# Attention scores contracted over 64 rows in two row halves, with four score banks and two job banks

**Profiler page.** One profiled execution on the slowest core, in us unless ns is written; L12 is line 12 of the kernel. 1 busy time (PEld: TensorE's weight loads), 2 busy tenths in 40 slices (PEclk: granted clock), 3 DMA queues, 4 the chain that ended last, 5 costly groups with the idle time before them and its releaser, 6 DMA issues.

```text
span 539.1 us, 10458 instructions
## 1 busy us (share of the span) xinstructions
PE 423.5 (79%) x2845; PEld 368.4 (68%) x2845; DVE 360.8 (67%) x1040; ACT 194.3 (36%) x488; POOL 185.1 (34%) x206
## 2 busy tenths in 40 slices
PE   6999999999999999999999674229898989990000
PEld 4566899897888988988889562129787878870000
DVE  3356376886886868868778545517777767780897
ACT  1023254342542534425525211015455445530133
POOL 5000000005032050140310504425777777774751
PEclk9689999999999999999999756559999999995555
DMA  6520241514514336045152201244665656622973
GB/s 159 148 70 2 49 138 29 140 41 127 158 54 123 107 101 176 14 120 156 41 153 70 79 19 58 72 129 148 188 186 176 184 174 182 187 64 90 327 252 111
DMA packets 63153, 64.70 MB, mean 120 GB/s; under 512 B 16697, under 2 KB 56982, under 8 KB 63131
## 3 DMA queue, kind: packets, MB, share of 16 engines
q1 hardware_dynamic: 55451, 47.56, 31.2%
q0 software_dynamic: 7680, 16.87, 8.8%
HBM read 35.94 MB, written 27.36 MB: 117 GB/s over the span
## 4 chain that ended last, share of the span: by engine, by line
PE 37%; DVE 25%; issue 15%; DMA 10%; POOL 9%; ACT 2%; SPq 1%; DVEq 1%; POOLq 1%
PE bank_o L646 8%; DMA parts<-qx,id_gate 8%; PE bank_m L597 6%; POOL parts L525 6%; PE bank_s L621 5%; PE bank_m L606 4%; PE bank_t L631 4%; DVE pb L997 3%; DVE mx L994 3%; POOL rows L514 3%; DVE att L1014 2%; PE bank_m L589 1%; PE bank_m L719 1%; DVE x_all L1290 1%; DVE qx L1264 1%
## 5 line engine op out<-in xcount | busy, mean ns | idle before, releaser
L514 POOL DMA_INDIRECT rows<-xs,slot x56 | 54.5, 973 | 273.4 <-DVE slot L1149 258.5
L525 POOL DMA_INDIRECT parts<-qx,id_gate x96 | 94.5, 985 | 43.2 <-issue 22.7
L646 PEld LDWEIGHTS bank_o<-vw,pt 128*128 128x128 f32 (+1 forms) x512 | 64.2, 195 | 10.7 <-issue 10.3
L621 PEld LDWEIGHTS bank_s<-kt,qx 128*128 128x128 f32 x512 | 67.9, 196 | 4.3 <-DMA qx<-qt 1.0
L646 PE MATMUL bank_o<-vw,pt 128*128 128x33 f32 (+1 forms) x512 | 66.7, 275 | 5.1 <-DVE att L1014 5.1
L621 PE MATMUL bank_s<-kt,qx 128*128 128x128 f32 (+1 forms) x512 | 68.6, 278 | 0.8 <-DMA qx<-qt 0.8
L833 ACT ACTIVATE pb<-pb 128x512 f32<-128x512 f32 (+1 forms) x64 | 36.9, 577 | 53.4 <-DVE pb L997 52.7
L841 ACT ACTIVATE pt<-bank_t 128x512 f32<-128x512 f32 (+1 forms) x64 | 37.9, 591 | 31.3 <-PE bank_t L631 30.8
L994 DVE TENSOR_REDUCE mx<-bank_s 128x4 f32<-128x512 f32 (+1 forms) x64 | 39.6, 618 | 12.3 <-PE bank_s L621 11.4
L1264 DVE TENSOR_SCALAR qx<-bank_m,id_gate 128x256 f32<-128x256 f32 x96 | 41.7, 476 | 3.5 <-PE bank_m L814 3.0
L997 DVE TENSOR_TENSOR pb<-bank_s,mx 128x512 f32<-128x512 f32 (+1 forms) x64 | 40.0, 625 | 3.7
(11 more groups left out here) (196 smaller groups left out, 765.5 us busy)
## 6 DMA issues: line engine op xcount, KB each, us to landing
qx<-parts SPq DMA_DIRECT2D x16, 512.0 KB, 4.6
xg<-rows SPq DMA_DIRECT2D x48, 129.0 KB
wqkv_sb<-rows SPq DMA_DIRECT2D x48, 129.0 KB
rows<-pad_rows SPq DMA_DIRECT2D x8, 516.0 KB, 7.2
keys_sb<-in_L_ffn_keys SPq DMA_DIRECT2D x16, 256.0 KB, 3.4
values_sb<-in_L_ffn_values SPq DMA_DIRECT2D x8, 512.0 KB, 6.2
xf<-in_x SPq DMA_DIRECT2D x8, 256.0 KB, 2.9
qx<-qt SPq DMA_DIRECT2D x64, 32.0 KB, 2.1
```

The source lines that it names most:

```text
L514: pool.indirect_dma_start(rows_dram, bass.IndirectOffsetOnAxis(ap=slot_of(b)[:, n:n + 1], axis=0), xs_of(b)[:, t, k, :], None).then_inc(sc ...
L525: pool.indirect_dma_start(parts_dram, bass.IndirectOffsetOnAxis(ap=id_gate[k][:, j, 0:1].bitcast(U32), axis=0), yb[k][:, j, :], None, boun ...
L621: last = pe.matmul(o[:, a * kw:a * kw + kw], qx[:, c * NQ + qb, 2 * a:2 * a + 2, :].rearrange("p h q -> p (h q)"), kt[:, c, k0:k0 + kw], s ...
L646: last = pe.matmul(bank_o[:, a * VC:a * VC + VC], pt[g % 2][0:kw, a * P:a * P + P], vw[0:kw, window, c * GP + a, :], start=True, stop=True)
```

**Starting point.**

- measured, median of 3: 540.71 us (538.83 to 541.98)
- profiled execution, span: 539.1 us
- TensorE matmuls busy: 423.5 us (79%)
- TensorE weight loads busy: 368.4 us (68%)
- VectorE busy: 360.8 us (67%)
- ScalarE busy: 194.3 us (36%)
- score matmuls (L621): 512 instructions, 68.6 us busy

**Task.**

```python
x = layernorm(x + attn(x))            # 16 heads of 16, causal window of 64
x = layernorm(x + xattn(x, ctx))      # one head of 256, 77 context rows, biases on q, k, v
x = layernorm(x + ffn(x))             # 32 experts of 128, top 4 by sigmoid gate

def attn(x):
    q, k, v = split_heads(x @ W_qkv)
    s = einsum('bhsd,bhtd->bhst', q, k) / sqrt(16) + window_mask
    return merge_heads(softmax(s) @ v) @ W_out
```

**Modification.** A score step now covers one block of 64 queries, that is two groups. Each matmul contracts 64 of the 128 partitions; the groups are no longer the two channel halves `c` but the two row halves `r` of the partitions, each with its own bank, and matmuls of the two halves alternate. There are four score banks instead of three, and the fourth probability buffer shares the room of a gather buffer of the experts' stage. Two job banks are left of three, so a job waits for the job two places ahead. VectorE does the rank step (`rows`) of the late batch ahead of softmax group 6 instead of behind it. The v pairs and the output heads are addressed to match the new groups.

```diff
-    SG = 3
+    SG = 4
+    HK = P // 2
...
+        xg0 = sb("xg0", [P, 2, ROW])
+        pb = [sb(f"pb{i}", [P, GP * P]) for i in range(SG - 1)] + [xg0[:].rearrange("p j r -> p (j r)")[:, 0:GP * P]]
...
-        bank_m = [ps(f"bank_m{i}") for i in range(3)]
+        bank_m = [ps(f"bank_m{i}") for i in range(2)]
...
-            last = JOBS[n - 3] if n >= 3 else JOBS[{0: 12, 1: 13, 2: 11}[n]]
-            count = b - LATE[last] + (1 if n >= 3 else 0)
+            last = JOBS[n - 2]
+            count = b - LATE[last] + (1 if n >= 2 else 0)
...
-            def score(b, g):
-                qb, c = g // DC, g % DC
+            def score(b, qb):
+
                 k0, kw = keys_of(qb)
-                n = b * NG + g
-                o = bank_s[g % SG]
-                w(pe, sub_done, n - before(g) + 1)
-                pe.matmul(o[:, 0:GP * kw], ident_bf[:], (mask0 if qb == 0 else mask)[:].rearrange("p a j -> p (a j)"),
-                          start=True, stop=False, skip_group_check=True)
-                for a in range(GP):
-                    if g == 0:
-                        pe.wait_ge(qx_in[a], b * 32 + 32)
-                    last = pe.matmul(o[:, a * kw:a * kw + kw], qx[:, c * NQ + qb, 2 * a:2 * a + 2, :].rearrange("p h q -> p (h q)"),
-                                     kt[:, c, k0:k0 + kw], start=False, stop=True, skip_group_check=True)
-                last.then_inc(s_ready, 1)
+                n = b * NG + 2 * qb
+                w(pe, sub_done, n - SG + 2)
+                for r in range(2):
+                    pe.matmul(bank_s[(2 * qb + r) % SG][:, 0:GP * kw], ident_bf[:],
+                              (mask0 if qb == 0 else mask)[:].rearrange("p a j -> p (a j)"),
+                              start=True, stop=False, skip_group_check=True)
+                for c in range(DC):
+                    for i in range(2):
+                        for r in range(2):
+                            a = 2 * r + i
+                            if qb == 0 and c == 0:
+                                pe.wait_ge(qx_in[a], b * 32 + 32)
+                            rows, at = slice(HK * r, HK * r + HK), (c * 2 + i) * kw
+                            last = pe.matmul(bank_s[(2 * qb + r) % SG][:, at:at + kw],
+                                             qx[rows, c * NQ + qb, 2 * a:2 * a + 2, :].rearrange("p h q -> p (h q)"),
+                                             kt[rows, c, k0:k0 + kw], start=False, stop=True, skip_group_check=True)
+                last.then_inc(s_ready, 2)
...
-                if front:
-                    score(b, 1)
...
                 if front:
-                    score(b, 2)
+                    score(b, 1)
                     turn_probs(b, 0)
...
                 for g in range(3, NG):
                     if front:
-                        score(b, g)
+                        if g % 2 == 0:
+                            score(b, g // 2)
                         turn_probs(b, g - 2)
                         attend(b, g - 3)
...
                 for g in range(3, NG):
+                    if late and g == 6:
+                        rows(t2)
                     if front:
                         soft_max(b, g)
                         normalise(b, g - 3)
...
-                    if late and g == 6:
-                        rows(t2)
```

More of the change, by code:

```diff
@@ L95, in decoder_layer @@
         vw = sb("vw", [P, 3, PAIRS, VC])
-        pb = [sb(f"pb{i}", [P, GP * P]) for i in range(SG)]
+        xg0 = sb("xg0", [P, 2, ROW])
+        pb = [sb(f"pb{i}", [P, GP * P]) for i in range(SG - 1)] + [xg0[:].rearrange("p j r -> p (j r)")[:, 0:GP * P]]
         pt = [sb(f"pt{i}", [P, GP * P]) for i in range(2)]
@@ L148, in decoder_layer @@
                 **{j: 2 for j in ("x2t", "lg", "rk")}}
-        job_bank = {j: bank_m[n % 3] for n, j in enumerate(JOBS)}
+        job_bank = {j: bank_m[n % 2] for n, j in enumerate(JOBS)}
         done = {j: sem("pe_" + j) for j in JOBS}
@@ L212, in slot_of @@
             return slot_last if isinstance(b, int) and b == B - 1 else slot
-        xg = [sb(f"xg{i}", [P, 2, ROW])[:] for i in range(2)] + [room(wqkv_sb, i * 2 * ROW, (2, ROW)) for i in range(2)]
+        xg = [xg0[:], sb("xg1", [P, 2, ROW])[:]] + [room(wqkv_sb, i * 2 * ROW, (2, ROW)) for i in range(2)]
         id_gate = [sb(f"id_gate{i}", [P, 2, 2]) for i in range(RING)]
@@ L306, in end, with heads_of @@
                 assert self.n == self.per, (self.n, self.per)
-        def before(g):
-            return {0: 2, 1: 2, 2: 5}.get(g, SG)
         def ctx_piece(i):
-            return bank_m[(i + 1) % 3]
+            return bank_m[i % 2]
+        def heads_of(t, r):
+            return t.rearrange("p (c a) v -> p c a v", c=DC)[:, :, 2 * r:2 * r + 2]
         def keys_of(qb):
@@ L556, in turn_context @@
                         n = h * HB + i
-                        pe.transpose(bank_s[1 + h][:, i * LK:i * LK + LK], ctx_sb[:, n, 0:P], ident[0:LK, 0:LK])
+                        pe.transpose(bank_s[2 + h][:, i * LK:i * LK + LK], ctx_sb[:, n, 0:P], ident[0:LK, 0:LK])
                         pe.transpose([bank_t, bank_o][h][0:TXT2, i * LK:i * LK + LK], ctx_sb[:, n, P:TXT], ident[0:LK, 0:LK])
                 for c in range(DC):
-                    o = bank_s[1][:, HB * LK + c * NE:HB * LK + c * NE + NE]
+                    o = bank_s[2][:, HB * LK + c * NE:HB * LK + c * NE + NE]
                     last = pe.transpose(o, sel_rows[:, c * P:c * P + P], ident[0:NE, 0:NE])
@@ L564, in make_context @@
             def make_context(i):
-                if i == 2:
+                if i == 0:
+                    pe.wait_ge(freed["k"], 1)
+                if i == 1:
                     pe.wait_ge(freed["v"], 1)
-                w(pe, ctx_added, i - 2)
+                w(pe, ctx_added, i - 1)
                 bank = ctx_piece(i)
@@ L634, in attend @@
             def attend(b, g):
-                qb, c = g // DC, g % DC
+                qb, r = g // 2, g % 2
                 kw = keys_of(qb)[1]
@@ L646, in attend @@
                     last = pe.matmul(bank_o[:, a * VC:a * VC + VC], pt[g % 2][0:kw, a * P:a * P + P],
-                                     vw[0:kw, window, c * GP + a, :], start=True, stop=True)
+                                     vw[0:kw, window, a // 2 * GP + 2 * r + a % 2, :], start=True, stop=True)
                 last.then_inc(pv_done, 1)
@@ L694, in round_ @@
                     make_context(0)
-                if front:
-                    score(b, 1)
-                if first:
                     make_context(1)
@@ L782, in _ @@
             pe.wait_ge(experts_in, 16 * 12)
-            bank_x, bank_h, bank_y = bank_s, [bank_t, bank_m[0]], bank_m[1:]
+            bank_x, bank_h, bank_y = bank_s, [bank_t, bank_m[0]], [bank_m[1], bank_s[3]]
             def tiles(s, k):
@@ L971, in keep_context @@
                     f = slice(h * HB * LK, (h + 1) * HB * LK)
-                    dve.tensor_copy(ctx_t[:, f], bank_s[1 + h][:, 0:HB * LK]).then_inc(ctx_kept, 1)
+                    dve.tensor_copy(ctx_t[:, f], bank_s[2 + h][:, 0:HB * LK]).then_inc(ctx_kept, 1)
                     dve.tensor_copy(ctx2_t[:, f], [bank_t, bank_o][h][0:TXT2, 0:HB * LK]).then_inc(ctx_kept, 1)
-                dve.tensor_copy(sel_t[:].rearrange("p c e -> p (c e)"), bank_s[1][:, HB * LK:HB * LK + DC * NE]).then_inc(ctx_kept, 1)
+                dve.tensor_copy(sel_t[:].rearrange("p c e -> p (c e)"), bank_s[2][:, HB * LK:HB * LK + DC * NE]).then_inc(ctx_kept, 1)
                 dve.wait_ge(ctx_loaded, 16 * 8)
@@ L994, in soft_max @@
                 dve.tensor_reduce(mx[g % SG][:], s3, AX.X, ALU.max).then_inc(mx_done, 1)
-                w(dve, t_done, n - before(g) + 1)
+                w(dve, t_done, n - SG + 1)
                 dve.wait_ge(mx_done, n + 1)
@@ L1010, in normalise @@
                 dve.wait_ge(rs_done, n + 1)
-                a3 = att[:, qb, c * GP * DH:(c + 1) * GP * DH].rearrange("p (a d) -> p a d", a=GP)
+                a4 = heads_of(att[:, qb, :].rearrange("p (a d) -> p a d", d=DH), r)
                 for h in range(2):
                     q = slice(WIN * h, WIN * h + WIN)
-                    dve.tensor_tensor(out=a3[q], in0=o3[q, :, h * DH:h * DH + DH],
-                                      in1=rs[g % 2][q].unsqueeze(2).broadcast_to([WIN, GP, DH]), op=ALU.mult)\
+                    dve.tensor_tensor(out=a4[q], in0=o3[q, :, h * DH:h * DH + DH].rearrange("p (c a) d -> p c a d", c=DC),
+                                      in1=rs[g % 2][q].rearrange("p (c a) -> p c a", c=DC).unsqueeze(3)
+                                      .broadcast_to([WIN, DC, 2, DH]), op=ALU.mult)\
                         .then_inc(norm_done, 1)
@@ L1263, in tiles @@
                     for j in range(2):
-                        ins = dve.tensor_scalar(yb[q][:, j, :], bank_m[1 + k % 2][:, j * D:j * D + D], id_gate[q][:, j, 1:2], None,
```

(1 more changed line is left out.)

**Estimate beforehand.** The prediction took TensorE and VectorE to share the limit in the eight batch rounds. Six rounds giving 5 us and two giving 2 us each made 540.7 - 9 = 532 us, range 525 to 541.

**After the run.** The kernel now needs 4.5% more time.

The kernel after the change takes 564.24 us (563.18 to 565.31) where the kernel before takes 541.0 us: ratio 1.0451, 95% interval 1.0409 to 1.0493. It is slower by 23 us; the forecast was 532 us. Every ratio in this document compares a kernel with executions of the kernel before made beside it and leaves out those that fell in a slower state, which the medians and ranges include.

The account below looks back on a forecast made before the run.

Parts of the forecast that it names:

- the row halves run side by side: Scores in the batch rounds: upper and lower rows overlap, so a pair costs about 0.9 us in place of 1.8.
- a pair of groups then saves somewhat less than 0.9 us: Scores: up to 0.9 us saved per pair, 3.5 us per round, less the changes between full and half rows.
- the 2.8 us that were forecast: TensorE in each batch round: some 2.8 us saved after the cost of changes between full and half rows.
- most of the saving doesn't reach the end: Batch rounds: most of TensorE's 2.8 us is not gained, as VectorE is as full from 241.0 to 263.9.
- a round would still win the 0.8 us for which VectorE waited: Rounds 2 to 7: VectorE's waits of 0.23 + 0.57 us are won, about 0.8 us each, 5 us over six rounds.
- delays normalisation 3, and attend 4 behind it, but not the sum of VectorE's work: Rank work moved ahead of softmax 6: later normalisation 3 and attend 4, VectorE's total work unchanged; no size given.
- two job banks cost little: Job banks: nearly all new waits are for an eviction that the data needed already; no size given.
- Rounds 0 and 1: First two batch rounds: less VectorE work there, so they may give 2 us each.
- The way to slower that was named: Scores: halves don't overlap, a pair costs 2.0 us for 1.8, attend 4 held up; 546 us; slower had chance 0.13.

**Why the prediction was wrong.**

The main cause of the 23 us is the clock of TensorE, and what pulled it down are two new waits of TensorE in each round. In the changed kernel four of five steady rounds had a granted clock of 0.84 to 0.88 and took 41.25 to 42.64 us; the one at full clock took 36.30 us. The difference, 21.4 us, is nearly the whole loss. One wait, 1.7 us, is ahead of attend 4 (the product of group 4's probabilities with v), which the early rank step of VectorE delays. The other, 1.1 us, is ahead of the transposes of group 1's probabilities, since the paired issue took away the scores that stood between two sets of transposes. With both waits filled by useless transposes, and all the rest of the change in place, every steady round was at full clock and the kernel took 543.8 us for 564.24.

Step by step:

- That the row halves run side by side, and that a pair of groups then saves somewhat less than 0.9 us, held. Sixteen half-row matmul instructions step in 1.09 us where two full groups took 1.76 us, and with the mask matmuls a pair takes 1.62 us for 2.22. TensorE's busy time fell by 2.4 us per round at full clock, for the 2.8 us that were forecast. This is what the Trainium skill says in TensorEngine Tiling (Array Packing), Key Properties: different tiles can load weights and multiply in parallel, and a change of tiling mode drains the array. The trace agrees with the first by the 1.09 us; eight half-row attend matmuls between full-row ones, 1.01 us for 0.82, fit the second but don't isolate it.
- That most of the saving doesn't reach the end because VectorE's fixed order is full held too: the round had 27.3 us of VectorE work before and after. TensorE's busy time in a full-clock round fell from 34.22 to 31.81 us and its idle time rose from 1.3 to 4.5 us: the saving became waiting.
- That a round would still win the 0.8 us for which VectorE waited failed. The wait for scores didn't vanish, it grew from 0.23 to 0.65 us, because the scores of group 4 are now released only when those of group 5 are done as well, 1.62 us of TensorE work for 1.11; the wait for the exponential of the logits stayed at 0.57 us. At full clock the round got longer, from 35.52 to 36.30 us.
- That the moved rank work "delays normalisation 3, and attend 4 behind it, but not the sum of VectorE's work" named the right mechanism and drew the wrong end from it. The sum stayed, but TensorE waited 1.73 us ahead of attend 4, for 0.4 us before. With five of the six rank instructions moved back behind normalisation 3 the wait fell to 0.18 us and the kernel took 549.35 us.
- That two job banks cost little held only in the sense of data: in the changed kernel's rounds TensorE's waits ahead of a job were for the job's own inputs (0.8 us at most) and not for a bank. No run changed the count of banks alone. The count is what put the instruction that frees the rank job's bank ahead of softmax 6, though; the other five instructions needn't have gone with it.
- The wait ahead of the transposes of group 1 wasn't seen at all. Before, the scores of group 3 stood between two sets of transposes that share one bank, and covered ScalarE's read of that bank. Issued earlier with group 2, they leave 1.1 us bare.
- That TensorE runs at full clock through the rounds was taken for granted, since it did before. This is the step that cost the 23 us. A wait of 1.7 us at full clock costs 1.7 us at most; here in four of five rounds a fall to 1.2 GHz followed it, some 10 us long, over a stretch where VectorE has little to do and nothing hides it: the eight matmuls of a projection took 3.55 us for 1.81, and the round was about 5 us longer.
- Rounds 0 and 1 gained 1.8 and 0.8 us, not 2 each.
- The way to slower that was named, row halves that don't overlap, wasn't the one. Score matmuls over all 128 rows in the same paired order were about as slow as the changed kernel (ratio 1.0435, 1.0343 to 1.0528, for 1.0451), so the half rows aren't the cause of the loss. Nor is the early rank step by itself: in the kernel before it cost 3 us (543.62 us).

With five of the six rank instructions moved back and the other wait filled by transposes the kernel took 541.18 us, equal to before (ratio 1.0009, 0.9987 to 1.0032). So with the clock's falls all but gone the change is worth nothing here: the 2.4 us that it takes from TensorE in a round lie where VectorE's chain sets the end, and the paired issue adds 0.5 us to that chain (36.02 us for 35.52).

What stays open: the changed kernel had one round with the same two waits and a full clock, so a wait makes a fall likely and not certain. Nor is 1.1 us the least that can be followed by one. In the kernel just named the clock fell once behind a wait of 0.78 us ahead of the rank products, where the kernel with both long waits filled waited 0.77 us in the same round and kept its clock. The kernel before waits up to 0.8 us in every steady round and kept its clock in all of them. What decides no run here tells. Filling was tried only inside the waits, so it isn't shown that the same work elsewhere in the round would do less. Putting other useful work between the two sets of transposes, in place of the filling, wasn't tried.

**What to carry to other kernels.**

- An engine that isn't the limit doesn't pay for being made faster, and TensorE can charge for it: shorter work opens waits, and after waits of 0.8 to 1.7 us the clock was halved for 3 to 14 us. Before TensorE work is taken out, ask where the waits will open and what comes after them.
- When work is grouped into bigger steps, look at what each small step used to cover: here one score group hid the read of a bank that two sets of transposes share.
- When a buffer's reader must be moved ahead, move the one instruction that frees the buffer and leave the rest: here that took the kernel from 564.24 to 549.35 us.

**What the runs showed of the hardware that was not expected.**

- How short the waits were, and how long what followed. In the changed kernel TensorE had been busy throughout in the 3 us before a wait of 1.72 us, and a granted clock of 0.50 followed for ten microseconds, with TensorE busy all that time. In the kernel with only the wait ahead of attend 4 filled, one wait of 1.11 us was followed by a clock of 0.50 for some fourteen microseconds, and two others of the same length by none. The Trainium skill, in TensorE: Matmul & The Clock Gate, A second HAM failure mode: psum-queue depth-cycling (HAM is that page's name for the monitor that gates the clock), tells of a kernel in which small idles between groups of matmuls make the clock swing between its two levels. The trace agrees that waits between dense stretches can do it, here of 1.1 and 1.7 us per round.
- Each wait costs by itself, and both together cost most. With only a wait ahead of attend 4 (the kernel before with the early rank step, where it was 1.0 us at most) the ratio was 1.0057. With only the one ahead of the transposes of group 1 it was 1.0125 (five rank instructions moved back) and 1.0244 (the other wait filled), with both 1.0451.
- Useless work can make a kernel faster: 24 transposes more per round, 2.7 us of TensorE time (34.53 us busy for 31.81 in a round at full clock), took 20 us off (543.8 us for 564.24).
